# Feed-forward second product: leading part of its second half ordered by blocks of tokens, two evictions moved, final tile over eight banks

## The diff under test

The second half of the second product starts with the first 8 chunks taken block by block (`pe_second_lead`), each block waiting for the eviction of its own bank; the other 24 chunks go as before. Of the four evictions of the first half, those of blocks 0 and 1 are placed one pair sooner in ScalarE's order, ahead of the SiLU of pair 13. The final tile has a path of its own (`pe_second_last`): its first half goes to banks 4 to 7, its second to banks 0 to 3 block by block, and ScalarE waits for each block by itself (semaphore `yl`).

```diff
+N_LEAD = 8
...
             for k in range(NHC):
-                if gt:
+                if gt and k == 0:
+                    self.pe_second_lead(pe, gt - 1)
+                elif gt and k >= N_LEAD:
                     self.pe_second(pe, gt - 1, 1, k)
...
-        for half in range(2):
-            for k in range(NHC):
-                self.pe_second(pe, NG - 1, half, k)
+        self.pe_second_last(pe)
+
+    def pe_out(self, pe, bank, half, hc, tb):
+
+        return pe.matmul(self.pb[bank],
+                         self.h2q[:, hc * TT + tb * 128:hc * TT + tb * 128 + 128],
+                         self.w2f[:, hc * D + half * 512:
+                                  hc * D + half * 512 + 512],
+                         start=(hc == 0), stop=(hc == NHC - 1))
+
+    def pe_second_lead(self, pe, gt):
+
+        for tb in range(NTB):
+            pe.wait_ge(self.S["ev_a"], gt * NTB + tb + 1)
+            for hc in range(N_LEAD):
+                ins = self.pe_out(pe, tb, 1, hc, tb)
+                if tb == NTB - 1:
+                    ins.then_inc(self.S["yb"], 1)
+
+    def pe_second_last(self, pe):
+
+
+        S = self.S
+        pe.wait_ge(S["h_ev"], NG * NHP)
+        for hc in range(NHC):
+            pe.wait_ge(S["q_cv"], (NG - 1) * NHP + hc // 2 + 1)
+            for tb in range(NTB - 1):
+                ins = self.pe_out(pe, 4 + tb, 0, hc, tb)
+                if hc == NHC - 1:
+                    ins.then_inc(S["yl"], 1)
+        pe.wait_ge(S["q_ti"], NG * NHP)
+        for hc in range(NHC):
+            ins = self.pe_out(pe, 7, 0, hc, NTB - 1)
+        ins.then_inc(S["yl"], 1)
+        for tb in range(NTB):
+            pe.wait_ge(S["ev_b"], (NG - 2) * NTB + tb + 1)
+            for hc in range(NHC):
+                ins = self.pe_out(pe, tb, 1, hc, tb)
+            ins.then_inc(S["yl"], 1)
...
                 if gt and p == A_TO // 2 - 1:
-                    self.act_out(ac, gt - 1, 0)
+                    self.act_out(ac, gt - 1, 0, (2, 3))
                 if p + 1 < NHP:
                     self.act_centre(ac, gt, p + 1)
+                if gt and p == A_TO // 2 - 2:
+                    self.act_out(ac, gt - 1, 0, (0, 1))
                 self.act_silu(ac, gt, p)
...
-    def act_out(self, ac, gt, half):
-        S = self.S
-        ac.wait_ge(S["yb" if half else "ya"], NHC * (gt + 1))
+    def act_out(self, ac, gt, half, blocks):
+        S = self.S
         n = 2 * gt + half
-        for tb in range(NTB):
+        for tb in blocks:
+            bank = tb
+            if gt == NG - 1:
+                ac.wait_ge(S["yl"], half * NTB + tb + 1)
+                bank = tb if half else 4 + tb
+            else:
+                ac.wait_ge(S["yb" if half else "ya"], NHC * (gt + 1))
             if n:
                 ac.wait_ge(S["o_st%d" % tb], 16 * n)
-            ac.activation(self.xa[tb], self.pb[tb], AF.Copy,
+            ac.activation(self.xa[tb], self.pb[bank], AF.Copy,
                           scale=self.sc2[gt % 2][:, tb:tb + 1]
                           ).then_inc(S["ev_b" if half else "ev_a"], 1)
```

More of the change, by code:

```diff
@@ L270, in semaphores @@
         w2_ld xq_ld iv_ld h_ps sm_ps h_ev h_seam h_edge h_a1 h_a3
-        h_t1 h_si h_ab h_mx m_fin m_tp m_dg m_bc q_ti q_cv ya yb ev_a ev_b r_x r_b
+        h_t1 h_si h_ab h_mx m_fin m_tp m_dg m_bc q_ti q_cv ya yb yl ev_a ev_b r_x r_b
         o_st0 o_st1 o_st2 o_st3""".split()
@@ L937, in pe_second @@
         for tb in range(NTB):
-            if hc == 0 and half:
-                pe.wait_ge(S["ev_a"], gt * NTB + tb + 1)
-            elif hc == 0 and gt:
+            if hc == 0 and gt:
                 pe.wait_ge(S["ev_b"], (gt - 1) * NTB + tb + 1)
[L942 to L947, removed]
+            ins = self.pe_out(pe, tb, half, hc, tb)
         ins.then_inc(S["yb" if half else "ya"], 1)
@@ L1686, in act_ffn @@
                 if gt and p == NHP - 3:
-                    self.act_out(ac, gt - 1, 1)
-        self.act_out(ac, NG - 1, 0)
-        self.act_out(ac, NG - 1, 1)
-    def act_out(self, ac, gt, half):
+                    self.act_out(ac, gt - 1, 1, range(NTB))
+        self.act_out(ac, NG - 1, 0, range(NTB))
+        self.act_out(ac, NG - 1, 1, range(NTB))
+    def act_out(self, ac, gt, half, blocks):
         S = self.S
-        ac.wait_ge(S["yb" if half else "ya"], NHC * (gt + 1))
         n = 2 * gt + half
-        for tb in range(NTB):
+        for tb in blocks:
[5 more added lines that the diff above has]
+                ac.wait_ge(S["yb" if half else "ya"], NHC * (gt + 1))
             if n:
                 ac.wait_ge(S["o_st%d" % tb], 16 * n)
-            ac.activation(self.xa[tb], self.pb[tb], AF.Copy,
+            ac.activation(self.xa[tb], self.pb[bank], AF.Copy,
                           scale=self.sc2[gt % 2][:, tb:tb + 1]
```

## What the kernel has to compute

```python
def bit_linear(x, w):
    xq = x + jax.lax.stop_gradient(act_quant(x) - x)      # per token: max |x| over features
    wq = w + jax.lax.stop_gradient(weight_quant(w) - w)
    return jnp.einsum('bsd,hd->bsh', xq, wq)
...
h = bit_linear(x, w1)                       # 1024 -> 4096
h = depthwise_conv1d(h.transpose(0, 2, 1), conv_w, conv_b)
h = h.transpose(0, 2, 1)
h = jax.nn.silu(h)
return bit_linear(h, w2)                    # 4096 -> 1024
...
x = x + _L0_attn_ref(xn, ...) + _L0_ffn_ref(xn, ...)
```

## Baseline

| what | value |
|---|---|
| time before, median of 3 runs | 1830.16 us (1824.99 to 1834.04) |
| the profiled execution: its own time | 1825.66 us |
| span of its slowest core (core 7) | 1824.1 us |
| mean granted TensorE clock, 8 cores | 0.965 to 0.969 |
| PE busy | 1592.5 us (87%) |
| DVE busy | 1384.3 us (76%) |
| ACT busy | 1095.2 us (60%) |
| matmuls of the second product (L942) | 2048, 492.2 us busy, 19.4 us idle before them |
| matmuls of the first product (L891) | 2048, 485.6 us busy, 21.6 us idle before them |
| chain that ended last | PE 62%, DVE 18%, issue 11%, ACT 5% |

### One profiled run, no edit

The page is one execution under the profiler, slowest core; times in us unless marked ns, Lnnn a source line. Parts: engine busy times, 40 slices in busy tenths (PEclk is TensorE's granted clock), DMA queues, the critical chain, the costliest instruction groups (busy, mean ns, idle before and its releaser), DMA issues.

```text
span 1824.1 us, 30338 instructions; the slowest of 8 cores (1817.4 to 1824.1 us)
## 1 busy us (share of the span) xinstructions
PE 1592.5 (87%) x9900; PEld 787.6 (43%) x9900; DVE 1384.3 (76%) x2038; ACT 1095.2 (60%) x1628; POOL 119.6 (7%) x163
## 2 busy tenths in 40 slices
PE   3777886999977778888669999999999999999996
PEld 1444553444545443434324444444444444444442
DVE  4665667788758877776979889798897988988830
ACT  3774564778621233445767677776776768777641
POOL 1110000000010000000000110101102011020101
PEclk9999998999989999999969999999999999999999
DMA  9719554994284345547600650825708347074333
GB/s 191 181 49 211 187 201 118 224 232 139 97 160 128 111 149 178 183 161 135 92 0 1 95 74 20 114 36 85 84 1 122 46 76 92 1 110 59 43 51 46
DMA packets 61754, 195.25 MB, mean 107 GB/s; under 512 B 6656, under 2 KB 9120, under 8 KB 56224
## 3 DMA queue, kind: packets, MB, share of 16 engines
q0 software_dynamic: 27024, 69.21, 28.8%
q1 hardware_dynamic: 34576, 124.10, 21.8%
HBM read 168.11 MB, written 77.61 MB: 135 GB/s over the span
## 4 chain that ended last, share of the span: by engine, by line
PE 62%; DVE 18%; issue 11%; ACT 5%; DMA 3%; DVEq 1%; ACTq 0%; POOL 0%; SPq 0%; POOLq 0%
PE pp L942 22%; PE pp L891 16%; PE pp L542 5%; PE pp L815 4%; PE pp L731 3%; PE pp L789 3%; DVE rs L1360 2%; DVE rs L1354 2%; DMA wr<-Wv 2%; DVE rs L1398 1%; DMA rs<-x 1%; DVE rs L1376 1%; DVE wr L1202 1%; DVE wr L1206 1%; ACT rs L1698 1%
## 5 line engine op out<-in xcount | busy, mean ns | idle before, releaser
L942 PE MATMUL pp<-wr,ag 128*128 128x512 fp8e4 x2048 | 492.2, 385 | 19.4 <-ACT rs L1698 19.2
L891 PE MATMUL pp<-rs,wr 128*128 128x512 bf16 x2048 | 485.6, 382 | 21.6 <-DVE rs L1442 10.5
L942 PEld LDWEIGHTS pp<-wr,ag 128*128 128x128 bf16 x2048 | 201.9, 99 | 276.2 <-issue 48.1
L891 PEld LDWEIGHTS pp<-rs,wr 128*128 128x128 fp8e4 x2048 | 199.2, 98 | 262.1 <-issue 31.3
L1746 ACT ACTIVATE rs<-rs,cb_sb,cw_sb 128x512 f32<-128x512 f32 x256 | 194.7, 808 | 93.4 <-DVE rs L1376 93.3
L1376 DVE TENSOR_TENSOR rs<-pp,rs 128x1024 f32<-128x1024 f32 x128 | 156.9, 1225 | 82.3 <-PE pp L891 78.7
L1708 ACT ACTIVATE hx<-rs 128x512 f32<-128x512 f32 x256 | 160.0, 629 | 51.3 <-DVE rs L1360 47.7
L1684 ACT CAST ag<-rs 128x1024 bf16<-128x1024 int16 x128 | 133.1, 1047 | 86.6 <-DVE rs L1442 77.4
L1360 DVE SCALAR_TENSOR_TENSOR rs<-rs,cw_sb 128x512 f32<-128x512 f32 x256 | 180.6, 748 | 0.0
L1354 DVE SCALAR_TENSOR_TENSOR rs<-rs,cw_sb 128x512 f32<-128x512 f32 x256 | 180.1, 746 | 0.0
L1442 DVE TENSOR_TENSOR rs<-hx,pp 128x1024 int16<-128x1024 f32 x128 | 145.5, 1218 | 10.6 <-PE pp L924 10.6
(11 more groups left out here) (163 smaller groups left out, 1723.9 us busy)
## 6 DMA issues: line engine op xcount, KB each, us to landing
wr<-w1T SPq DMA_DIRECT2D x32, 1024.0 KB, 5.8
wr<-w2T SPq DMA_DIRECT2D x32, 1024.0 KB, 6.2
rs<-x SPq DMA_DIRECT2D x32, 512.0 KB, 7.0
out<-rs SPq DMA_DIRECT2D x32, 512.0 KB, 2.8
out<-x POOLq DMA_DIRECT2D x8, 2048.0 KB, 26.8
out<-bo POOLq DMA_DIRECT2D x8, 2048.0 KB, 28.6
out<-rs POOLq DMA_DIRECT2D x64, 256.0 KB, 9.5
xq_sp<-rs SPq DMA_DIRECT2D x32, 256.0 KB, 4.1
```

The source lines that it names most:

```text
L891: ins = pe.matmul(pb[4 + 2 * (g % 2) + j], self.w1f[:, kc * DH + hc * 128: kc * DH + hc * 128 + 128], xq[:, kc], start=(kc == 0), stop=(kc ...
L942: ins = pe.matmul(self.pb[tb], self.h2q[:, hc * TT + tb * 128: hc * TT + tb * 128 + 128], self.w2f[:, hc * D + half * 512: hc * D + half * ...
```

## Forecast, written ahead of the run

TensorE was taken to bound the feed-forward half. 20 us at seven seams (2.9 each) and 9 us in the final tile make 29 from 1830, about 1801; 1803 us was taken, 1792 to 1817 in 8 of 10 cases.

## Timing with the edit

Faster: a run takes 1.8% less time than it did.

The changed kernel takes 1797.79 us (median) against 1832.1 us for the kernel before in the same comparison; the ratio is 0.9824, 95% interval 0.9806 to 0.9841. Each of the two medians takes in one execution in a second, slower state of the chip (1952.94 and 1941.09 us), while the ratio compares fast executions alone. The forecast was 1803 us, with a range of 1792 to 1817.

The account below looks back on a forecast made before the run.

Parts of the forecast that it names:

- gap of 2.6 us: At each seam, TensorE's time from the first product's end (1366.54) to the second half's steady stream (1369.80), three matmuls between.
- a wait for the running maximum: At each seam TensorE reaches the transposes at 1376.9, the maximum is ready at 1378.1; some 1.3 us come back.
- 1.6 us of slow clock: Behind each seam's gap, 3.2 us at clock 0.50 cost 1.6 us; without the gap no fall was expected.
- In the final tile 9 us go: Final tile: wait of 3.28 us with slow restart, about 5; stop between halves, about 2; fewer evictions and stores, 2 us.
- The way to a slower kernel: At every seam, earlier evictions delay SiLU of pair 13 and VectorE's chain, maximum 7 us later; near 1842 us; slower 0.03.
- The 2 us added for a slow clock behind the new wait: Forecast set at 1803 instead of 1801 us, as the new wait may bring the slow clock back at some seams.

## Afterwards

### Why the prediction was right

The direction and the time were right: 1803 us forecast, 1798 measured. Of the terms behind it one held, one was too large and one too small, and that their sum came so close was luck.

The main cause of the measured gain is that TensorE, which bounds the feed-forward, no longer stops for evictions: this brings 17.0 us at the seven seams, about half of it from the slow clock that followed the stops, and 7.8 us in the final tile. A seam is the place where a tile's first product ends and the second half of the second product of the tile before begins. Another 5.5 us come from the very end, where one store and no longer four stands behind the last matmul. The two parts of the change are independent: made at the seams alone it shortened the feed-forward by 17.0 us, made in the final tile alone by 14.0 us, together 31 us against 30.3 us for both at once.

- *A seam loses its gap of 2.6 us, but 1.3 us come back as a wait for the running maximum.* Right. The wait is 1.35 us (1.70 at one of the seven; the forecast's own times, 1378.1 less 1376.9, give 1.2), the net gain of the two is 1.18 us a seam where 1.3 were forecast, and the maximum is ready 11.73 us after the end of the first product both before and after. That it is this wait that limits the gain was shown twice. With the evictions put back in their old place TensorE waited 1.53 us for them and hardly any time for the maximum (0.02 us at most), and the distance from tile to tile grew by 0.12 us only. With the maximum read eight matmuls later its wait vanished and the feed-forward became 5.1 us shorter.
- *Each seam also wins back 1.6 us of slow clock, which makes 20 us in seven.* The mechanism was right, the size too large: in the kernel before, the clock fell from 2.4 to 1.2 GHz behind only 42 of 48 seams seen, and a fall cost 1.38 us: the distance from one tile to the next was 116.18 us with a fall, 114.80 us without, and 113.62 us after the change. Gap 7 x (114.80 - 113.62) = 8.3 us and clock 7 x 42/48 x 1.38 = 8.5 us make 16.8 us, against the 17.0 measured, where 9 and 11 us were forecast. So half of what the seams gained is clock. On this point the Trainium skill, "TensorE: Matmul & The Clock Gate", Part 1, says that the number of slow matmuls at the start of one kernel differs from run to run. That is said of the start, which no run here tests; what the trace shows is of the same kind, as equal gaps on one core were followed by a clock of 1.00 in one place and 0.59 in another.
- *In the final tile 9 us go: 5 for the wait behind the quantisation, 2 between the halves, 2 at the end.* Too small. From the last transposes to the last matmul it went from 82.06 to 74.23 us on the mean of the eight cores, 7.8 us where 5 + 2 were forecast. The end was mis-sized: from the last matmul to the end of the span it went from 12.86 to 7.33 us, 5.5 us in place of 2. The forecast's 2 us cover that the last of four stores is issued three steps of 0.58 us later than a single one, but not that four stores in flight together land later: from the last issue to the end it was 9.7 us with four and 5.9 us with one. With the last half put back to chunk by chunk, so that its four stores go out together, the part behind the last matmul took 4.9 us longer, and the matmuls ahead of it took the same time.
- *The way to a slower kernel: the earlier evictions hold up ScalarE and VectorE, so that the maximum comes late.* It did not happen; the two evictions found the product ready, and the maximum kept its 11.73 us. (Its price does not follow from its terms: 7 us at each of seven seams on top of 1801 us would end near 1850 us and not 1842.)

The sum, 29 us forecast and 30.3 us found, was closer than its terms by luck, since the seams were set 3 us too high and the final tile 4 to 5 us too low. The 2 us added for a slow clock behind the new wait were not needed: the clock was 1.00 in all 48 intervals seen of the changed kernel.

What the forecast did not see is that the two parts of the seam's edit do the same work. Either of them takes TensorE to within half a microsecond of the point where the maximum bounds the seam: by the distance from tile to tile the leading part alone lost 0.12 us a seam against both, the moved evictions alone 0.51 us.

### What to carry to other kernels

When a wait on the bounding engine is taken away, look for the next event that the engine must meet, and price the gain only up to it: here 1.35 us came straight back of a gap of 2.8 us (waits of 1.53 and three times 0.20 us, and some 0.17 us lost at each of the four), and when that was removed too, about 1.1 us came back at yet another place. Count the clock with a gap, but from several gaps and not from one. At the end of a program, let the last pieces of output finish one after the other, so that a single store stands behind the last matmul.

### What the runs showed of the hardware

- The granted clock fell to 1.2 GHz behind 42 of 48 seams in which 1.53 us of waiting were followed by three single matmuls, the next behind 0.20 us more each time, 2.1 us in all; and on all eight cores behind the wait of 3.28 us in the final tile of the kernel before. It stayed at 2.4 GHz in all 48 seams with one wait of 1.53 us and a dense stream, and in all 48 with two matmuls, 1.58 us, one single matmul and 0.20 us. It also stayed there at 16 stops of 0.98 us followed by three single matmuls in the same way, 1.6 us in all (eight cores of two kernels). So single matmuls held apart did not bring a fall by themselves; the falls stood behind the longest idle time, and what exactly decides is not shown.
- A wait of 1.35 us ahead of the transposes left the clock at 1.00 in all 48 intervals, which are 113.56 to 113.92 us long.
- A matmul stream that stops loses some 0.17 us more than the idle time that the trace shows, as the matmul's end is hidden in a stream: 48 matmuls take 10.52 us, 0.216 us from start to start, though each is listed with 0.38 us.
- Accumulating stores of 256 KB landed 6.1 to 6.6 us after their issue (medians) when four went out together at the end, and 3.6 to 4.1 us when they went out 6.9 us apart.
